# Expert tiles of a gated cross-attention and MoE block: a ring of twelve pair columns, copied last in VectorE's step, and indirect transfers without fences

### What is the reference?

```python
x = x + tanh(g_xattn[0]) * xattn(layernorm(x), ctx, ctx, lens, ...)      # x: 16 x 256 x 256
x = x + tanh(g_ffn[0]) * ffn(layernorm(x), gate, w0, w1, wo)

def ffn(x, gate, w0, w1, wo):                     # 8 experts, E = 256, H = 512
    logits = einsum('ble,en->bln', x, gate)
    top_w, top_i = top_k(logits, 2)
    weights = zeros_like(logits).at[b, l, top_i].set(softmax(top_w))
    mult = silu(einsum('ble,neh->blnh', x, w0)) * einsum('ble,neh->blnh', x, w1)
    return einsum('blne,bln->ble', einsum('blnh,nhe->blne', mult, wo), weights)
```

### What does the change do?

The ring of pair columns grows from 6 to 12, so the copy for tile n waits for the scatter of tile n-12 instead of n-6. In VectorE's step the copy moves from the first place to the last. GpSimd loses the one-element additions ahead of each gather and scatter, with their semaphores, and its tile steps are written out instead of looping. The loop of the other engines has 12 steps, runs 4 times, and has 24 written-out steps ahead of it and 24 behind it. The number of tiles is 71 instead of 72.

```diff
--- before.py
+++ after.py
@@ -25,7 +25,7 @@
 NE, FH, TOPK = 8, 512, 2
 HC = FH // P
 NTOK = B * S
-TILES = NTOK * TOPK // P + NE
+TILES = NTOK * TOPK // P + NE - 1
 COLS = NTOK // P
 LCOLS = NE * COLS + NE
 EPS = 1e-5
@@ -120,7 +120,7 @@
         tok, rec = sb("tok", [P, T * TOPK], f32), sb("rec", [P, T * TOPK, 2], i32)
         lst = sb("lst", [P, LCOLS, 2], i32)
 
-        RING = 6
+        RING = 12
         pair = sb("pair", [P, RING, 2], i32)
         xg = xin
         gTh, gTl = (w[:, :, :].rearrange("p k (a q) -> p (k a) q", a=1) for w in (xTh, xTl))
@@ -128,7 +128,6 @@
         hid = [w[:, :, :].rearrange("p a q -> p (a q)") for w in (qt2, qp)]
         hTh, hTl = (w[:, :, :, :].rearrange("p g a q -> p (g a q)")[:, 0:2 * FH].rearrange("p (r q) -> p r q", r=2) for w in (qh, ql))
         yw = o
-        fencep = sb("fencep", [1, 2], f32)
         fence = sb("fence", [1, 1], f32)
         zrow = sb("zrow", [P, D], f32)
 
@@ -148,7 +147,7 @@
                  "oT_done oT_hi oT_lo wo_done xc_done x1_done "
                  "route1 route2 edelta wsplit wsplit_hi "
                  "tables list_back pair_done gathered0 gathered1 gT_ps gT_hi gT_lo up_done silu_done hid_done hT_ps hT_hi hT_lo "
-                 "down_done y_done scattered gather_go scatter_go").split()
+                 "down_done y_done scattered").split()
         s = {n: sem(n) for n in names}
 
         def wait(eng, name, v):
@@ -280,7 +279,7 @@
                 for j in range(U):
                     step(eng, b, j)
 
-        ITER = TILES // RING
+        ITER = -(-TILES // RING)
 
         def run_tiles(eng, step):
 
@@ -298,7 +297,7 @@
 
             k = k - n
             it, k = it + k // RING, k % RING
-            if isinstance(it, int) and not 0 <= it < ITER:
+            if isinstance(it, int) and not (0 <= it < ITER and it * RING + k < TILES):
                 return None
             return it, k, it * RING + k
 
@@ -910,6 +909,19 @@
 
         def vector_tile(dve, it, k):
             V = nc.vector
+            if at := tile_at(it, k, -1):
+                i, kk, n = at
+                wait(dve, "gT_hi", n + 1)
+                V.tensor_tensor(gTl[:, kk % 2, :], bank[4][:, 0:KC * P], gTh[:, kk % 2, :], ALU.subtract).then_inc(s["gT_lo"], 1)
+            if at := tile_at(it, k, 0):
+                i, kk, n = at
+                wait(dve, "silu_done", n + 1)
+                wait(dve, "hT_ps", n - 1)
+                V.tensor_tensor(hid[kk % 2], sg[kk % 2], bank[2 * (kk % 2) + 1][:, :], ALU.mult).then_inc(s["hid_done"], 1)
+            if at := tile_at(it, k, 1):
+                i, kk, n = at
+                wait(dve, "hT_hi", n + 1)
+                V.tensor_tensor(hTl[:, kk % 2, :], bank[5][:, :], hTh[:, kk % 2, :], ALU.subtract).then_inc(s["hT_lo"], 1)
             if at := tile_at(it, k, -3):
 
                 i, kk, n = at
@@ -918,19 +930,6 @@
                     wait(dve, "list_back", 16)
                 wait(dve, "scattered", (n - RING + 1) * 16)
                 V.tensor_copy(pair[:, kk, :], lst[:, bass.ds(col, 1), :].squeeze(1)).then_inc(s["pair_done"], 1)
-            if at := tile_at(it, k, -1):
-                i, kk, n = at
-                wait(dve, "gT_hi", n + 1)
-                V.tensor_tensor(gTl[:, kk % 2, :], bank[4][:, 0:KC * P], gTh[:, kk % 2, :], ALU.subtract).then_inc(s["gT_lo"], 1)
-            if at := tile_at(it, k, 0):
-                i, kk, n = at
-                wait(dve, "silu_done", n + 1)
-                wait(dve, "hT_ps", n - 1)
-                V.tensor_tensor(hid[kk % 2], sg[kk % 2], bank[2 * (kk % 2) + 1][:, :], ALU.mult).then_inc(s["hid_done"], 1)
-            if at := tile_at(it, k, 1):
-                i, kk, n = at
-                wait(dve, "hT_hi", n + 1)
-                V.tensor_tensor(hTl[:, kk % 2, :], bank[5][:, :], hTh[:, kk % 2, :], ALU.subtract).then_inc(s["hT_lo"], 1)
 
         @block.vector
         def _(dve):
@@ -1103,16 +1102,11 @@
                 i, kk, n = at
                 wait(pool, "pair_done", n + 1)
                 wait(pool, "gT_ps", n - 1)
-
-                wait(pool, "gather_go", n)
-                Q.tensor_tensor(fencep[:, 0:1], mhalf[0:1, 0:1], mhalf[0:1, 0:1], ALU.add).then_inc(s["gather_go"], 1)
                 Q.indirect_dma_start(xg[:, kk % 2, :], None, xn_dram.ap(), bass.IndirectOffsetOnAxis(pair[:, kk, 0:1], 0)).then_inc(s[f"gathered{kk % 2}"], 16)
             if at := tile_at(it, k, 2):
                 i, kk, n = at
                 wait(pool, "y_done", n + 1)
                 wait(pool, "scattered", n * 16)
-                wait(pool, "scatter_go", n)
-                Q.tensor_tensor(fencep[:, 1:2], mhalf[0:1, 0:1], mhalf[0:1, 0:1], ALU.add).then_inc(s["scatter_go"], 1)
                 Q.indirect_dma_start(out, bass.IndirectOffsetOnAxis(pair[:, kk, 0:1], 0), yw[:, kk % 2, :], None,
                                      compute_op=ALU.add).then_inc(s["scattered"], 16)
 
@@ -1143,7 +1137,8 @@
             pool.wait_ge(s["xn_out"], 16 * B)
             pool.wait_ge(s["x1_out"], 16 * B)
             pool.wait_ge(s["rows_init"], 32)
-            run_tiles(pool, gpsimd_tile)
+            for n in range(-RING, TILES + RING):
+                gpsimd_tile(pool, n // RING, n % RING)
             pool.wait_ge(s["scattered"], 16 * TILES)
```

More of the change, by code:

```diff
@@ L912, in vector_tile @@
             V = nc.vector
-            if at := tile_at(it, k, -3):
-                i, kk, n = at
[L916 to L920, removed]
             if at := tile_at(it, k, -1):
@@ L933, in vector_tile @@
                 V.tensor_tensor(hTl[:, kk % 2, :], bank[5][:, :], hTh[:, kk % 2, :], ALU.subtract).then_inc(s["hT_lo"], 1)
+            if at := tile_at(it, k, -3):
+                i, kk, n = at
+                col = table(dve, tabc, n, LCOLS - 1)
+                if isinstance(n, int) and n == 0:
+                    wait(dve, "list_back", 16)
+                wait(dve, "scattered", (n - RING + 1) * 16)
+                V.tensor_copy(pair[:, kk, :], lst[:, bass.ds(col, 1), :].squeeze(1)).then_inc(s["pair_done"], 1)
         @block.vector
```

### Where does the old version spend its time?

The page is one execution under the profiler, slowest core; times in us unless marked ns, Lnnn a source line. Parts: engine busy times, 40 slices in busy tenths (PEclk is TensorE's granted clock), DMA queues, the critical chain, the costliest instruction groups (busy, mean ns, idle before and its releaser), DMA issues. The chain is left out here.

```text
span 1086.6 us, 28769 instructions
## 1 busy us (share of the span) xinstructions
PE 941.8 (87%) x8720; PEld 697.4 (64%) x8721; DVE 717.1 (66%) x1988; ACT 551.4 (51%) x1579; POOL 657.8 (61%) x811
## 2 busy tenths in 40 slices
PE   6899999999899899999989981888888888888894
PEld 6678877677677777767767761555555555555552
DVE  6579899999999999999999884333332323332331
ACT  3477766666666666666666650333333333333331
POOL 2756676786777687678677744355555555555553
PEclk9899999999999999999999995899999999999998
DMA  6121212122122121212212111132222232222332
GB/s 217 48 63 34 81 55 81 29 63 74 28 76 61 44 66 54 82 28 64 72 28 71 57 37 40 34 50 49 48 48 48 48 48 48 48 48 42 51 52 25
DMA packets 84426, 60.91 MB, mean 56 GB/s; under 512 B 44498, under 2 KB 76834, under 8 KB 84386
## 3 DMA queue, kind: packets, MB, share of 16 engines
q1 hardware_dynamic: 68514, 41.44, 13.4%
q0 software_dynamic: 15872, 18.95, 10.8%
HBM read 36.90 MB, written 18.42 MB: 51 GB/s over the span
## 5 line engine op out<-in xcount | busy, mean ns | idle before, releaser
L603 ACT ACTIVATE e<-bank,nmx 128x77 f32<-128x77 f32 x512 | 124.1, 329 | 160.2 <-DVE nmx L743 160.2
L920 DVE COPY pair<-lst 128x2 int32 x72 | 12.2, 170 | 252.6 <-DMA out_dram<-o,pair 247.6
L678 ACT ACTIVATE xTh<-bank 128x256 f16<-128x256 f32 x72 | 27.6, 383 | 241.1 <-PE bank L517 241.1
L1061 POOL TENSOR_TENSOR qt<-qs,cst 128x256 f32<-128x256 f32 x128 | 96.9, 775 | 66.6 <-DVE adr L909 40.5
L1116 POOL DMA_INDIRECT out_dram<-o,pair x72 | 114.2, 1586 | 37.3 <-issue 34.9
L1073 POOL TENSOR_TENSOR ql<-qp,qh 128x512 bf16<-128x512 f32 x64 | 82.1, 1283 | 65.2 <-ACT qh L628 64.9
L504 PE MATMUL bank<-w0h,xTh 128*128 x144 | 55.6, 386 | 52.0 <-DVE xTl L924 51.5
L408 PE MATMUL bank<-cst,e 128*77 128x128 f32 x512 | 84.7, 288 | 17.5 <-ACT e L603 17.4
L749 DVE TENSOR_TENSOR pTl<-bank,pTh 77x512 bf16<-77x512 f32 x128 | 86.7, 677 | 15.2 <-ACT pTh L595 15.1
L1115 POOL TENSOR_TENSOR fencep<-mhalf 1x1 f32<-1x1 f32 x72 | 13.2, 184 | 137.1 <-ACT o L694 118.9
L595 ACT ACTIVATE pTh<-bank 77x512 f16<-77x512 f32 x128 | 77.3, 604 | 35.8 <-PE bank L408 35.7
(11 more groups left out here) (211 smaller groups left out, 3319.7 us busy)
## 6 DMA issues: line engine op xcount, KB each, us to landing
stage<-in_L_ffn_w_kernel_dram SPq DMA_DIRECT2D x32, 256.0 KB
kbd<-kst SPq DMA_DIRECT2D x128, 38.5 KB, 2.2
xin<-in_x_dram SPq DMA_DIRECT2D x16, 256.0 KB
stage<-in_L_ffn_wo_kernel_dram SPq DMA_DIRECT2D x16, 256.0 KB
xres<-in_x_dram SPq DMA_DIRECT2D x16, 256.0 KB, 2.7
out_dram<-xres SPq DMA_DIRECT2D x16, 256.0 KB, 2.2
xn_rows<-xn SPq DMA_DIRECT2D x16, 256.0 KB, 2.3
cin<-in_ctx_dram SPq DMA_DIRECT2D x16, 77.0 KB
```

Of the source, the lines that this page charges most:

```text
L603: last = nc.scalar.activation(e[:, j % 2, cols], bS[j % 2][:, cols], ACT.Exp, bias=nmx[:, j % 2, h:h + 1])
L1061: Q.tensor_tensor(qt2[:, a, :], qs[:, 1 - a, :], cst[:, col:col + S], ALU.mult).then_inc(s["qt2_done"], 1)
```

### How fast was the old version?

| what | value |
|---|---|
| time of the kernel, median of 3 runs | 1088.14 us |
| span of the profiled execution | 1086.6 us |
| TensorE (PE) busy over the span | 941.8 us, 87% |
| GpSimd (POOL) busy over the span | 657.8 us, 61% |
| VectorE idle before the copy into `pair` (L920), x72, released by the scatter's DMA | 252.6 us |
| TensorE idle before the first up product of a tile (L504), x144, released by VectorE (L924) | 52.0 us |
| GpSimd idle before the fence of the scatter (L1115), x72, mostly released by ScalarE (L694) | 137.1 us |
| the scatter (L1116), x72, as an instruction of GpSimd | 1586 ns |
| the gather (L1109), x72, as an instruction of GpSimd | 993 ns |

### Did it help?

New time over old: 0.9521, so faster.

| | before | after |
|---|---|---|
| time, median | 1088.31 us (4 runs, 1086.9 to 1088.53) | 1035.52 us (4 runs, 1034.15 to 1036.71) |
| ratio to before | | 0.9521, 95% interval 0.9505 to 0.9536 |
| span of the profiled execution | 1086.6 us | 1032.6 us |
| TensorE busy | 941.8 us, 87% | 928.6 us, 90% |
| VectorE idle before its copy into `pair`, released by the scatter | 247.6 us (of 252.6 us idle before it) | 0.3 us |

The change saves 52.8 us; 60.5 were forecast. The time is inside the range and 7.5 us above the point.

A forecast was written before the change was run, and what follows sets the result against it. TensorE's 4.57 us step was to bound the expert tiles, the scatter chain under it at about 4.3. 70 intervals x 4.6 = 322 us instead of 382.5; 1088.1 - 60.5 = 1027.6, said as 1028 us, range 1023 to 1041.

The forecast's parts named there:

- this wait: Expert tiles: VectorE's copy waits for the scatter of three tiles earlier, ahead of TensorE's subtraction; 252.6 us idle, to be cut.
- TensorE's own step: Expert tiles: up projections without a gap start 4.57 us apart, one of two remaining rivals for the pace.
- The chain of scatters: GpSimd: each scatter starts after the last landed, 4.56 us apart; without the 0.18 us fence about 4.3, under TensorE's.
- The pace: Expert tiles: 4.6 us per tile instead of 5.39, over 70 intervals 322 us instead of 382.5.
- a little: Expert tiles: allowance above TensorE's floor for loop edges and GpSimd's jitter, within the 4.6 us per tile.
- Fences and written-out tiles: GpSimd: the fence's 0.18 us leaves the gap between scatters; the written-out form had no term.
- The dropped tile: Expert tiles: 70 intervals instead of 71, counted within the 60.5 us saved.
- The strongest case against: Unfenced transfers crowd: landing 5 us, not 3.85, 5.45 a tile, 1087 to 1090 us; within 0.2% 0.02, slower 0.01.

### Why the prediction came out right, and where it missed

**Main cause of the gain.** VectorE's copy of a tile's pair column waited for a scatter that had just been issued, and the subtraction that TensorE needs stood behind it. With the copy moved to the end of VectorE's step as the only edit, the kernel took 1046.1 us instead of 1088.5; with twelve columns instead of six as the only edit, 1048.2 us. Either alone brings about 41 of the 52.8 us, and they don't add: with both, and 71 tiles, it took 1041.7 us with GpSimd's fences (one-element additions ahead of its indirect transfers) and its loop kept. The forecast named this wait and said that it would go, and it went: up projections that had started 4.57 and 6.22 us apart in turn now start 4.55 us apart. It did not say that one of the two edits is nearly enough.

**TensorE's own step, forecast 4.57 us:** measured 4.55 to 4.56 in the stretch shown. Right. The granted clock is 1.00 from 700 to 1000 us of the span, the higher of the two levels (2.4 GHz), before and after.

**The chain of scatters, forecast about 4.3 us:** this is the step that missed. It took a fence (0.18 us) out of the 4.56 us between two scatters of the kernel before. That interval was not set by the landing: the second scatter started 0.94 us after its result was ready, as 55 of the 60 scatters in GpSimd's loop did within 0.01 us. In the kernel after, with the tiles written out and the fences gone, the time from one scatter's landing to the next one's start is 0.79 us, of which 0.54 and 0.19 us pass with the engine waiting for nothing in the profile; with 3.85 us of landing that is 4.64 us. So the chain of scatters is a floor of its own there, a little above TensorE's and not below. With the fences put back this gap was 0.83 us: removing them took 0.04 us out of it and not 0.18. The floor hangs on the form of GpSimd's code. In looped code, with fences, a scatter whose result had long been ready started 0.41 us after the landing, 4.18 us after the one before. The forecast gave the form of the code no term. A loop without fences was not run. A run that left a third of the down projection out, 0.43 us of TensorE's step, showed that the chain sets the pace in the kernel after: 1031.1 us instead of 1035.5, where 30 us would have come if TensorE had been the limit. That scatters have to be chained at all, the forecast took from the kernel. The Trainium skill says why, in DMA: Bandwidth & Descriptors, Rules for kernel authors: an accumulating DMA reads its destination and writes it later, and another write in between is lost. No run here left that wait out.

**The pace, forecast 4.6 us, measured 4.72:** over 70 intervals that is 8.7 us (from 4.724), more than the whole miss of 7.5; the first scatter also starts 2.1 us earlier than before. The eight intervals over 4.9 us hold 7.1 us of it above 4.64 each: 3.9 us in four starts that came 1.59 to 2.15 us after the landing instead of 0.79, 2.6 us in three with a scatter that took 4.2 to 5.1 us to land, 0.6 us in one with a late result. The forecast allowed "a little" for this, where about a microsecond at every ninth tile came: with TensorE at 4.56 and the scatters at 4.64 us there is hardly any slack, and what is lost once isn't made up. The late starts do not come from GpSimd's code written out: with the fences back and the loop back, the 37th and the 54th interval were 5.96 and 5.90 us, after the change 5.61 and 5.96. What makes them is open, and so is what made the slow landings.

**Fences and written-out tiles:** the forecast counted a fence with 0.18 us of the chain and the written-out form with nothing. On top of the ring and the moved copy they are worth 6.2 us together (1041.7 against 1035.5). Put back alone, the fences cost 4.5 us (1040.0 us); the loop on top of them cost 1.7 us more, which lies within the intervals. On the kernel before, with the copy's wait still in place, fences out and tiles written out were worth 23.0 us (1064.9 us). There the way from a ready result to the landing of its scatter was part of every round of two tiles, and the edit cut the start after the result from 0.93 to 0.28 us. Of these 0.65 us the loop had 0.50 and the fence 0.15: written-out tiles with a fence, at both ends of the kernel before, started as little as 0.42 to 0.43 us after their result. Gains that share a path don't add: 42.4 + 23.0 would be 65.4 us.

**The dropped tile:** forecast as one interval, 4.6 us. The kernel with both VectorE edits and 71 tiles took 4.4 us less than that with the copy moved and 72. That agrees, but the ring differs too, and the dropped tile wasn't run alone.

**The strongest case against,** that the transfers crowd each other and a scatter takes 5 us to land, did not come: its median from start to landing is 3.8 us in both kernels. The longest landing is 4.1 us before and 5.1 us after.

### What carries over to other kernels?

When an engine that feeds the bottleneck waits for a transfer, look at what stands behind that wait in its order: moving the wait to the end of the step can be worth as much as a deeper ring, and doing both pays once. Then compute the next floor of a chain of transfers from its landing time and the time from landing to the next start. Read that gap where the landing, and not the result, came last, and in the form of code that the new kernel will have: here it was 0.41 us looped and 0.79 us written out, and an instruction of 0.18 us taken out of it gave back 0.04. Where two floors are within 0.1 us of each other, a late start is hardly made up, so add the late ones to the sum.

### What did the runs show of the hardware?

- In written-out code of GpSimd an indirect DMA that had to wait for another's landing started 0.79 us after it (0.54 and 0.19 us of "issue"), and 0.83 us after it with a one-element addition ahead. Where it had to wait for its result only, it started 0.28 us after that, and 0.43 us with the addition.
- In a loop, with the addition, the same instruction started 0.93 us after its result in 55 of 60 cases, but 0.41 us after a landing when the result had long been ready. So the loop was slower after a result and faster after a landing.
- An accumulating scatter of 128 rows of 1 KB took 3.8 us to land in the median of the kernel after (3.6 to 5.1 us), and GpSimd was busy with it for 1.58 us of that. The Trainium skill, in DMA: Bandwidth & Descriptors, Anatomy of one DMA, gives about 2.0 us plus the bytes over 436 GB/s for a DMA from GpSimd. That makes an estimate of 2.3 us for these 128 KB. The measured time is 1.5 us longer, and the measurement decides.
- Some scatters start about a microsecond late, and at the same tiles in kernels with different code: the 37th and 54th interval were 5.61 and 5.96 us after the change, 5.95 and 5.90 with the copy moved alone, 5.55 and 5.88 with TensorE's step cut. The same data in every run is what these have in common, but no run varied it.
- With the ring of 12, the moved copy and the fences, GpSimd's steps in a loop gave a scatter interval of about 5.04 us at most third tiles and 4.55 us between; written out the median was 4.66 us. The mean was the same, 4.80 and 4.79 us.
